# A recurrence with a mixture of experts: the state summed in a PSUM bank, and sums and products moved to ScalarE and GpSimd

## The diff under test

- The state is put once into a PSUM bank of its own by a product with the identity; each gradient is then added to it there by the matmul itself. ScalarE makes a second copy of the errors, scaled by the step size, as the gradient's operand, and copies the summed state back to SBUF for the next memory product. VectorE's update is gone.
- The bank of the eighths becomes the state's; the eighths go to the unused columns of the transposes' bank (the first two chunks' to an experts' bank).
- For chunks 0 to 57 GpSimd adds the eight pair sums to four quarter sums, and VectorE reduces four terms instead of eight.
- The product of silu and readout moves from VectorE to GpSimd; its factor 0.5 moves into two constants of the setup and routing.
- The lists of all engines are put in another order inside the pass.

```diff
+QUARTERED = CHUNKS - 6
+OUT_ITER = [n + 2 if n + 2 < LAST_ITER or n + 1 >= LAST_ITER else n + 1 for n in SILU_ITER]
...
-        eighth_bank = pb("eighth_bank", [P, 512])
+        state_bank = pb("state_bank", [P, 512])
...
+        def eighth_region(j):
+            if j < 2:
+                return e_bank[E_BANKS - 1][:].rearrange("p e c -> p (e c)")[:, 0:64]
+            return t_bank[:, 0, P:P + 64]
...
+            def quarters(j):                                # GpSimd
+                pool.wait_ge(paired, j + 1)
+                if j >= 3:
+                    pool.wait_ge(summed, j - 2)
+                fourth = EXPERTS // 4
+                nc.gpsimd.tensor_tensor(quad[:, j % 3].rearrange("p e c -> p (e c)"),
+                                        pair[:, j % 3, 0:fourth].rearrange("p e c -> p (e c)"),
+                                        pair[:, j % 3, fourth:].rearrange("p e c -> p (e c)"),
+                                        ALU.add).then_inc(quartered, 1)
+            def product(g):                                 # GpSimd
+                ...
+                nc.gpsimd.tensor_tensor(sg[:, r, 0:n], silu2[:, r, 0:n], y[:, r, 0:n], ALU.mult).then_inc(sg_ready, 1)
...
+            def error_scaled(j):                            # ScalarE
+                act.wait_ge(err_done, j + 1)
+                ...
+                nc.scalar.activation(err_scaled[:, j % 2, :], err_ps, ACT.Copy, scale=neg_g[:]).then_inc(step_ready, 1)
+            def update(j):
+                act.wait_ge(grad_done, j + 1)
+                act.wait_ge(state_ready, j + 1)
+                nc.scalar.activation(state, state_ps.rearrange("p (h c) -> p h c", h=HALVES),
+                                     ACT.Copy).then_inc(state_ready, 1)
...
             for k in range(1, LAST_ITER):                   # ScalarE
+                product4_out(k + PROD4)
+                error_scaled(k)
                 if chunk(k + TURN):
                     turned_high(k + TURN)
-                if chunk(k + PROD4):
-                    product4_out(k + PROD4)
-                error_out(k)
                 if chunk(k + SQUARE):
                     squares_out(k + SQUARE)
                 if chunk(k + TURN):
                     turned_full(k + TURN)
-                if chunk(k + PROD4):
-                    eighths_out(k + PROD4)
+                if chunk(k + SQUARE):
+                    turned_squares_out(k + SQUARE)
+                error_out(k)
+                update(k)
+                eighths_out(k + PROD4)
+                if chunk(k + SQUARE):
+                    fourths_out(k + SQUARE)
+                for g in group_after(k, MARKED):
+                    exponent(g)
                 if chunk(k + NORM):
                     normalize(k + NORM)
-                if chunk(k + SQUARE):
-                    turned_squares_out(k + SQUARE)
-                for g in group_after(k, MARKED):
-                    exponent(g)
                 for j in experts_at(k):
                     experts_out(j)
-                if chunk(k + SQUARE):
-                    fourths_out(k + SQUARE)
...
-            def update(j):                                  # VectorE
-                dve.wait_ge(grad_done, j + 1)
-                dve.wait_ge(state_ready, j + 1)
-                nc.vector.scalar_tensor_tensor(out=state, in0=grad_ps.rearrange("p (h c) -> p h c", h=HALVES),
-                                               scalar=neg_g[:], in1=state, op0=ALU.mult,
-                                               op1=ALU.add).then_inc(state_ready, 1)
...
             def sum_experts(j):
-                if j < DIRECT:
+                if j < QUARTERED:
+                    dve.wait_ge(quartered, j + 1)
+                    terms = quad[:, j % 3]
+                elif j < DIRECT:
                     dve.wait_ge(paired, j + 1)
                     terms = pair[:, j % 3]
...
             for k in range(1, LAST_ITER):                   # VectorE
-                if chunk(k + SQUARE):
-                    masked_gram(k + SQUARE)
                 if chunk(k - 1 + SQUARE):
                     second_factor(k - 1 + SQUARE)
...
-                for g in finished:
-                    product(g)
...
-                if not routed:
-                    update(k)
+                if chunk(k + GRAM):
+                    masked_gram(k + GRAM)
...
-                if routed:
-                    update(k)
...
             def gradient_half(j, h):                        # TensorE
                 if h == 0:
-                    pe.wait_ge(err_ready, j + 1)
-                ins = nc.tensor.matmul(grad_ps[:, h * COLS:(h + 1) * COLS],
-                                       xs[:, j % X_RING, h * P:(h + 1) * P], err[:, j, :], start=True, stop=True)
+                    pe.wait_ge(step_ready, j + 1)
+                ins = nc.tensor.matmul(state_ps[:, h * COLS:(h + 1) * COLS],
+                                       xs[:, j % X_RING, h * P:(h + 1) * P], err_scaled[:, j % 2, :],
+                                       start=False, stop=True, skip_group_check=True)
...
+            def begin_state():
+                pe.wait_ge(state_ready, 1)
+                nc.tensor.matmul(state_ps.rearrange("p (h c) -> p h c", h=HALVES), ident[:], state, start=True,
+                                 stop=False, skip_group_check=True)
...
                 memory_half(k, 0)
                 beside(0)
                 memory_half(k, 1)
                 beside(1)
+                product4(k + PROD4)
+                beside(2)
+                errors(k)
+                beside(3)
                 if chunk(k + TURN):
                     transposes(k + TURN)
-                beside(2)
-                product4(k + PROD4)
-                beside(3)
-                errors(k)
-                beside(4)
                 if chunk(k + SQUARE):
                     squares(k + SQUARE)
+                beside(4)
+                gradient_half(k, 0)
                 beside(5)
-                product8(k + PROD4)
+                gradient_half(k, 1)
                 beside(6)
-                gradient_half(k, 0)
-                beside(7)
-                gradient_half(k, 1)
-                beside(8)
                 if chunk(k + SQUARE):
                     turned_squares(k + SQUARE)
                 if chunk(k + GRAM):
                     gram(k + GRAM)
-                beside(9)
-                product12(k + PROD4)
-                beside(10)
+                beside(7)
+                product8(k + PROD4)
+                beside(8)
                 if chunk(k + SQUARE):
                     fourth_power(k + SQUARE)
-                beside(11)
+                beside(9)
                 if chunk(k + SQUARE):
                     fourth_sum(k + SQUARE)
+                beside(10)
+                product12(k + PROD4)
+                beside(11)
```

More of the change, by code:

```diff
@@ L134, in program @@
         err = sb("err", [P, CHUNKS, COLS])
+        err_scaled = sb("err_scaled", [P, 2, COLS])
         top = sb("top", [P, CHUNKS, 8])
@@ L155, in program @@
         pair = sb("pair", [P, 3, EXPERTS // 2, COLS])
+        quad = sb("quad", [P, 3, EXPERTS // 4, COLS])
         z_sum = sb("z_sum", [P, CHUNKS, COLS])
@@ L178, in program @@
         p4s_ps, prod4_ps = factor_bank[:, 0:p4s_w], factor_bank[:, p4s_w:p4s_w + 96]
-        eighth_ps, prod12_ps = eighth_bank[0:FULL_M, 0:64], eighth_bank[0:FULL_M, 32:64]
-        prod8_ps = eighth_bank[0:64, 0:64]
+        def eighth_region(j):
+            if j < 2:
+                return e_bank[E_BANKS - 1][:].rearrange("p e c -> p (e c)")[:, 0:64]
+            return t_bank[:, 0, P:P + 64]
         mem_ps, err_ps = chain_bank[:, 0:COLS + VR], chain_bank[:, P:P + COLS]
-        grad_ps = chain_bank[:, 2 * P:2 * P + HALVES * COLS]
+        state_ps = state_bank[:, 0:HALVES * COLS]
         norm_ps = e_bank[E_BANKS - 1][:, 0, 0:EXPERTS]
@@ L227, in program @@
         p4_done = sem("p4_done")
+        p4s_done = sem("p4s_done")
         m4_ready = sem("m4_ready")
@@ L240, in program @@
         err_ready = sem("err_ready")
+        step_ready = sem("step_ready")
         grad_done = sem("grad_done")
@@ L247, in program @@
         paired = sem("paired")
+        quartered = sem("quartered")
         summed = sem("summed")
@@ L398, in pairs @@
                     pool.wait_ge(gated, gated_by_vector(j))
-                if j >= 3:
+                if 3 <= j < QUARTERED + 3:
+                    pool.wait_ge(quartered, j - 2)
+                if j >= QUARTERED + 3:
                     pool.wait_ge(summed, j - 2)
@@ L438, in readout @@
                                         ALU.add).then_inc(y_ready, 1)
+            def product(g):
+                r, n = g % G_RING, size(g)
+                pool.wait_ge(silu_ready, g + 1)
+                pool.wait_ge(y_ready, g + 1)
+                if g >= G_RING:
+                    pool.wait_ge(out_ready, g - G_RING + 1)
```

(51 more changed lines are left out.)

## The program it belongs to

```python
# x: 8 x 1024 x 256
xn = layernorm(x)
v = xn @ Wkv[256:].T + bkv[256:]
def step(W, xt, vt):                       # over 1024 steps, 8 rows in each
    y = xt @ W.T
    return W - eta * scale * ((y - vt).T @ xt), y
s = scan(step, W0, xn, v)
probs = softmax(xn @ router_w.T + router_b)
top_p, top_i = top_k(probs, 6); top_p /= sum(top_p) + EPS
gate = scatter(top_p, top_i)               # 8192 x 16
ffn = sum_e(xn @ expert_w[e] * gate[:, e]) / max(sum(gate), EPS) + EPS * sum(top_p)
return x + s * silu(ffn)
```

## Where the time went without the edit

| | |
|---|---|
| time, median of 3 (lowest to highest) | 302.56 us (301.73 to 303.36) |
| the profiled execution: its time, and the span of its slowest core | 302.91 us, 301.1 us |
| spans of the eight cores | 296.2 to 301.1 us |
| TensorE matmul busy | 270.2 us, 90% |
| TensorE weight load busy | 254.6 us, 85% |
| VectorE busy | 268.6 us, 89% |
| ScalarE busy | 185.2 us, 62% |
| GpSimd busy | 176.5 us, 59% |

### One profiled run, no edit

How to read it: one execution, slowest core, us unless ns; L and a number is a source line. 1 busy time by engine, 2 the same in 40 slices (tenths; PEclk the granted TensorE clock), 3 DMA queues, 4 the chain that set the end, 5 groups by cost and what they waited for, 6 DMA issues and landing times. The chain is left out here.

```text
span 301.1 us, 9527 instructions; the slowest of 8 cores (296.2 to 301.1 us)
## 1 busy us (share of the span) xinstructions
PE 270.2 (90%) x2800; PEld 254.6 (85%) x2800; DVE 268.6 (89%) x1194; ACT 185.2 (62%) x682; POOL 176.5 (59%) x400
## 2 busy tenths in 40 slices
PE   6479999999999999999999999999999999999930
PEld 5468999999999998989899899989899988899820
DVE  0797566889999999999999999999999998999996
ACT  1425577676666776667667676767566766675420
POOL 3044362485639665675559564775468775665482
PEclk9595899999999999999999999999999999999995
DMA  3799700000000000000000000000000000000000
GB/s 93 222 287 333 268 3 2 1 3 2 10 2 12 1 3 11 2 11 2 10 3 12 1 12 2 1 11 3 11 2 11 2 11 2 15 3 7 5 4 17
DMA packets 4657, 10.66 MB, mean 35 GB/s; under 512 B 1664, under 2 KB 3328, under 8 KB 3712
## 3 DMA queue, kind: packets, MB, share of 16 engines
q1 hardware_dynamic: 4176, 9.44, 10.2%
q10 hardware_dynamic: 432, 0.63, 0.7%
HBM read 9.02 MB, written 1.05 MB: 33 GB/s over the span
## 5 line engine op out<-in xcount | busy, mean ns | idle before, releaser
L1204 PE MATMUL e_bank<-w_hi,xt_lo 128*128 128x256 f16 x256 | 68.3, 273 | 0.0
L402 POOL TENSOR_TENSOR pair<-prod 128x256 f32<-128x256 f32 x62 | 47.3, 765 | 33.5 <-DVE prod L820 33.5
L1204 PE MATMUL e_bank<-w_lo,xt_hi 128*128 128x256 f16 x256 | 65.1, 273 | 0.0
L1204 PE MATMUL e_bank<-w_hi,xt_hi 128*128 128x256 f16 x256 | 64.8, 276 | 0.0
L372 POOL TENSOR_TENSOR xt_lo<-xt,xt_hi 128x256 f16<-128x256 f32 x64 | 43.1, 673 | 26.2 <-ACT xt L539 23.5
L533 ACT ACTIVATE xt_hi<-t_bank 128x256 f16<-128x256 f32 x64 | 24.5, 383 | 43.0 <-PE t_bank L1089 43.0
L380 POOL TENSOR_SCALAR_AFFINE_SELECT s<-m 128x128 f32<-128x128 f32 x64 | 24.9, 389 | 44.4 <-DVE m L775 44.4
L1170 PE MATMUL chain_bank<-state_vr,xt 128*128 128x80 f32 x256 | 44.6, 271 | 3.1 <-DVE state_vr L809 3.0
L1170 PEld LDWEIGHTS chain_bank<-state_vr,xt 128*128 128x128 f32 x256 | 38.6, 194 | 7.3 <-DVE state_vr L809 6.4
L820 DVE TENSOR_TENSOR prod<-z_raw,gate 128x512 f32<-128x512 f32 x62 | 41.9, 678 | 0.3 <-issue 0.3
L520 ACT ACTIVATE xs<-x_all,shift,root 128x256 f32<-128x256 f32 x64 | 38.0, 596 | 1.9 <-DVE shift L705 1.4
(11 more groups left out here) (115 smaller groups left out, 819.1 us busy)
## 6 DMA issues: line engine op xcount, KB each, us to landing
x_all<-x_rows SPq DMA_DIRECT2D x7, 1024.0 KB, 16.9
x_all<-x_rows SPq DMA_DIRECT2D x1, 768.0 KB, 5.9
out_rows<-z_sum SPq DMA_DIRECT2D x12, 64.0 KB, 1.7
w_raw<-experts ACTq DMA_DIRECT2D x1, 512.0 KB, 7.5
x_all<-x_rows SPq DMA_DIRECT2D x1, 256.0 KB, 6.9
out_rows<-z_sum SPq DMA_DIRECT2D x8, 32.0 KB, 1.5
state_raw<-state_t ACTq DMA_DIRECT2D x1, 80.0 KB, 6.8
bias_eta<-bias ACTq DMA_DIRECT2D x1, 24.5 KB, 5.1
```

The costliest lines, as they stand in the source:

```text
L402: nc.gpsimd.tensor_tensor(pair[:, j % 3].rearrange("p e c -> p (e c)"), prod[:, j % 3, 0:half].rearrange("p e c -> p (e c)"), prod[:, j % ...
L1204: ins = nc.tensor.matmul(bank[:, own, :], x, w[:, own, :], start=(piece == 0), stop=(piece == PIECES - 1), skip_group_check=True)
```

## A guess before measuring

TensorE alone was taken to set the pass after the change; winning 0.2 us of its waiting in each of 62 passes gives 12.4 us, nothing at head or tail, so 302.6 - 12.4 is about 290 us, range 284.5 to 297.

## Measured

The edit cost 2.3% of the run time.

The changed kernel takes 309.21 us (308.48 to 309.94), beside 302.14 us for the kernel before on the same chip: a ratio of 1.023, 95% interval 1.019 to 1.028. It is 7 us slower; the forecast was 12 us faster.

The account below looks back on a forecast made before the run.

Parts of the forecast that it names:

- TensorE's named waits: TensorE's stalls in mid-kernel, all that can be won: 4.3 us in 12.3 passes, 0.35 us each, 21.7 us in all.
- 0.2 us a pass: Part of TensorE's waiting counted on as won in each of the 62 passes, 12.4 us in all.
- puts the state and the products ahead of their users: New order inside the pass, expected to shorten TensorE's waits; gain counted at 0.2 us a pass.
- The wait ahead of the fourth power's product: TensorE's weight loads stand still 2.3 us there in the profiled 50 us, because VectorE's results come late.
- relief of VectorE: VectorE loses update, half the sum's terms and output product: about 0.75 of 3.93 us a pass, leaving some 3.2.
- TensorE is the floor: TensorE, at 3.7 us a pass, alone sets the mid-kernel pass after the change; ScalarE and GpSimd stay under it.
- the wait for the state: TensorE's loads stand still 2.0 us ahead of the memory product in the profiled 50 us, waiting for VectorE's state.
- The way named as the strongest to the other side: State passes ScalarE twice; its fuller list makes TensorE wait 0.1 us more a pass: 309 us; slower by over 0.5%: 0.07.
- The mean pass: Each of the 62 passes in mid-kernel was taken as about 4.05 us, 12 to 13 in 50 us.
- ScalarE's two added copies: A scaled copy and a state copy add some 0.45 us a pass to ScalarE's load of 2.8 us.
- the reduction of four terms: VectorE's sum over half the terms, estimated at about 0.3 us a pass, against 0.59 us before.

## Looking back

### Why the prediction was wrong

**The main cause.** The change came with a new order of TensorE's list that puts two products too close behind what they need. With the work on the same engines as in the changed kernel, and only TensorE's and ScalarE's lists put in an order that gives both products back about the distance they had before, the kernel took 297.6 us where the changed one takes 309.2. The order costs 11.6 us; without that cost the changed kernel is some 4 to 5 us faster than the kernel before (302.5 us beside that run, ratio 0.986). The cost came back in two steps:

- The errors' product (the inverse times the residual) stands 0.57 us of work behind the second memory product, and the way over VectorE's residual needs 0.78 us. It waits in every pass in which nothing else is late, and the pass without another stall rises from 3.75 to 4.05 us. With the squares' product put between them, and the turned squares and the Gram product ahead of the gradient, that pass was 3.79 us and the kernel took 304.8 us: 4.4 us less. The 33 passes of this kind from 50 to 280 us gave back 8.6 us; the passes that wait at the next point grew.
- The fourth power's product stands 0.3 us behind the memory product where it stood 0.6 us behind it. VectorE delivers its operand, the second factor, late in some 22 passes, those with routing and statistics, and there the early place makes the wait longer by about 0.3 us. With this product behind the squares as well the kernel took 297.6 us: another 7.2 us, and the waits fell from 20.3 to 11.0 us.

**The step that failed.** The prediction took TensorE's named waits (4.3 us in 12.3 passes) as what could be won, and counted on 0.2 us a pass. Of the order it said only that it "puts the state and the products ahead of their users", and it put the cost of the new order at nothing, without a reason. It looked at one side of each move. The wait ahead of the fourth power's product, which the relief of VectorE was to shorten, grew from 12.1 to 15.0 us (50 to 280 us), and a new one of 5.8 us stands ahead of the errors' product. A product that moves forward in the list is ready earlier for its user, and is itself nearer to its producer. The trace of before had the number that was needed: the starts of the second memory product and of the errors' product lie 0.90 us apart, 0.33 us of it the transposes and one experts' matmul, which the change moves away. What is left, 0.57 us, could be held against the way it has to cover: the memory product's modelled 0.35 us, the residual's 0.24, and the two handoffs. Even without the handoffs that is 0.59 us, already more than 0.57; with them, 0.19 us together in the kernel after, it is 0.78. An estimate from these numbers, 3.75 us for the unhindered pass and 0.21 more, gives a shortest pass of 3.96 us, against a mean of 4.12 before, and so little or no gain.

**What was right.** TensorE is the floor: a pass without a stall takes 3.75 us in the kernel before and 3.79 us in the repaired order, in which VectorE is 87% busy, and 94% with the sums and the output product back on it. The state through the PSUM bank and ScalarE works as foretold: the wait for the state, 6.1 us before, is gone, and no wait for ScalarE, fuller as it is (39.07 us busy of 50), stands in TensorE's list of waits from 50 to 280 us. The way named as the strongest to the other side was that TensorE waits for the fuller ScalarE, 0.1 us more a pass, and the kernel ends at 309 us. It has the right time by luck: the added waits are for VectorE's residual and second factor, not for ScalarE's copies.

**What was mis-sized.** The mean pass was taken as 4.05 us and is 4.12. ScalarE's two added copies were put at 0.45 us and take 0.29 + 0.23 us. The relief of VectorE was put at 0.75 us a pass. Busy time by pass length gives 48.25 / 50 x 4.118 = 3.97 us before and 42.08 / 50 x 4.234 = 3.56 after (means of 100 to 250 us), so 0.41 us. One reason is that neighbouring operations overlap: the update lasted 0.28 us, but the next one on VectorE started 0.20 us after it. Another is the reduction of four terms, 369 ns and not 300. The third is GpSimd. With the quarter sums it has a third long operation in a row, and some small operations of VectorE that fall under GpSimd's end only when these do. GpSimd and VectorE in the kernel after:

```profile
200.17 0.73 POOL L418 TENSOR_TENSOR pair<-prod 128x256 f32<-128x256 f32 x1
200.86 0.67 POOL L386 TENSOR_TENSOR xt_lo<-xt,xt_hi 128x256 f16<-128x256 f32 x1
```

```profile
200.21 0.71 DVE L932 TENSOR_TENSOR total<-sel_sum,rdenom 128x4 f32<-128x4 f32 x1
200.95 0.60 DVE L938 TENSOR_SCALAR acc<-total 128x4 f32<-128x4 f32 x1
```

The first, 4 elements wide, ends at 200.92, just behind GpSimd's operation that ends at 200.90; the second ends at 201.55, behind the one that ends at 201.53. From 50 to 250 us the guarded total (the second of them) takes 488 ns on average in the changed kernel and 170 ns in the kernel before; with the quarter sums left out and the output product on VectorE it takes 170 ns again. The total ahead of it does not follow the sums so: 404 ns before, 589 ns in the changed kernel, and still 541 ns without the sums. By the Trainium skill (SBUF — State Buffer, "Who interferes with whom") VectorE and GpSimd share a port pair as an exclusive lock, and a VectorE instruction in a two-port mode, or with two SBUF inputs beside a GpSimd instruction that reads SBUF, contends for it. The trace agrees: both operations end within 0.02 us of GpSimd's. This was not the cause of the loss: with GpSimd's added work taken away the kernel took 310.3 us instead of 309.2, and in the repaired order 296.7 instead of 297.6. Relief and hindrance about cancel, within about 1 us in each order.

**What stays open.** Which part of the 4 to 5 us by which the repaired order beats the kernel before is the state in PSUM and which the better order was not measured: the repaired order was not run with the state's update on VectorE. The waits from 50 to 280 us only suggest the former: 6.1 us for the state are gone, while the wait ahead of the fourth power's product is 11.0 us where it was 12.1. Why a pass without a stall takes 3.79 us and not 3.75 was not looked into. The waits of 11.0 us that remain ahead of the fourth power's product lie in passes with routing and statistics; how much of them is VectorE's list and how much operations held up by GpSimd was not separated beyond the sums.

### What to carry to other kernels

When a change reorders the list of the engine that is the floor, take from the trace, for each product that moves, the work that stands between it and its producer, and hold it against the way over the other engine (the producer's duration, the other engine's operation, two handoffs: 0.78 us here). A product that is moved forward for its user is moved toward its producer, and relieving a busy engine need not gain anything: here the sums on GpSimd were worth about 1 us either way. The lists of all engines have to be reordered together (TensorE's alone cost 32 us), and a wait of 0.2 us in each pass hardly shows in the table of waits (5.8 us in 22 entries) but shows at once in the shortest pass.

### What the runs showed of the hardware

- TensorE stands at a product whose operand is late, with independent work behind it in the list: one experts' matmul was followed by nothing for 1.2 us (start 166.07 to 167.27), though the experts' matmul that stands behind the late product does not use the late operand. That is also what the Trainium skill says (TensorE: Matmul & The Clock Gate, "The mechanism"): matmuls start and end in the order of the list.
- A product that had to wait costs more than the wait: in 41 passes of the changed kernel the errors' product gave way to the next matmul after 0.21 us, and its weight load started 0.03 us ahead of it (207.41 and 207.44); in the order in which it did not stall it was 0.14 us and 0.11 us in 62 passes.
- Scaling by a tile in ScalarE's copy made it 288 ns for 128x32, where the plain copy of the same PSUM tile took 191 ns in the same kernel.
